# Masked cross-attention stage: the softmax sums and their reciprocals are taken before the product with the values, on other engines

## The chip, the cores and the metric

The kernel runs on one core of a Trainium2 chip. A core has five engines with a queue each, in order: TensorE (PE in the profile; its weight loads are shown as PEld), VectorE (DVE), ScalarE (ACT), GpSimd (POOL) and SyncE (SP, which here only starts transfers). They wait for each other through semaphores. The metric is the device time of one launch in microseconds, the median of several executions.

## The reference, cut to what matters

The model is a chain of six blocks on x of shape 64 x 64 x 256. Only the first one is touched. Its core, with 16 heads of 16 columns, 64 queries and 256 keys per batch element:

```python
def _L0_xattn_ref(query, keys, values, mask, Wq, bq, Wk, bk, Wv, bv, Wo, bo):
    q = (query @ Wq.T + bq).reshape(N, Lq, HEADS, HEAD_DIM).transpose(0, 2, 1, 3)
    k = (keys @ Wk.T + bk).reshape(N, Lk, HEADS, HEAD_DIM).transpose(0, 2, 1, 3)
    v = (values @ Wv.T + bv).reshape(N, Lk, HEADS, HEAD_DIM).transpose(0, 2, 1, 3)
    energy = jnp.einsum('bhqd,bhkd->bhqk', q, k)
    energy = jnp.where(mask[:, None, None, :] == 0, jnp.float32(-1e+20), energy)
    attention = jax.nn.softmax(energy / np.sqrt(HEAD_DIM), axis=-1)
    out = jnp.einsum('bhqk,bhkd->bhqd', attention, v)
    out = out.transpose(0, 2, 1, 3).reshape(N, Lq, EMBED)
    return out @ Wo.T + bo

x = x + _L0_xattn_ref(_layernorm(x, axis=-1), ctx_1024, ctx_1024, mask_BxS2_ik0, ...)
```

## The kernel before

The six blocks run one after the other, each as a stage with a barrier behind it. The first, `stage_masked_attention`, works on 32 units; a unit is two batch elements, that is 128 rows of x. Nothing schedules its work: each engine has one function `body(u, k, first, last)` that lists what it does in unit u, in order, and the engines meet at semaphores. The middle 28 units run in a hardware loop of two units per turn; k is the half of the double buffers.

The work is software-pipelined by hand. While unit u's probabilities are turned and multiplied with the values, the same body projects q, k and v of unit u+1 and normalises x of unit u+2.

- A unit has 8 **steps** t (two batch elements, `b`, of 4 steps). A step holds two tiles of probabilities of 128 x 256, each with two heads of 64 queries in the partitions.
- `scores(u, k, b)` on PE (L726 on) puts the negated scores of one batch element, 4 steps, into four PSUM banks. It waits until the minima of the batch element before have been read out of the banks (`min_found`).
- `find_min(u, k, t)` on DVE (L953 on) adds the mask table `shut` to two score tiles, writes them to `prob` and gives the minimum of each row. `exp(u, t)` on ACT (L881 on, L886) replaces the two tiles with exp(minimum - value).
- `turn_probs(u, t)` on PE (L743 on, L752) transposes the two tiles into the one bank `turn`; `copy_turned(u, t)` on ACT or DVE (L894, L976) takes them out to `probT`. The next step's transposes wait for that copy.
- `attend(u, k, j)` (L755 on, L770), four times in a unit, multiplies two steps' `probT` with the values (16 matmuls) and, for the softmax sums, with a tile of ones (16 more).
- `pick` on DVE (L1000 on) takes the right half of each pair of heads out of the bank, for the values and for the sums; `invert` (L1021) inverts the sums; `scale_o` on POOL (L621) multiplies; `project_o` on PE (L723) projects the result with W_o, and `finish` adds it to x.
- For unit u+1: `turn_ctx` transposes the context (two halves, PSUM banks `ring[0]` and `ring[1]`), `copy_ctx` on ACT and `ctx_lo` on DVE split it into a high and a low part, `project_q`, `project_k`, `project_v` multiply, `copy_q`/`q_lo`, `copy_k`/`k_lo` and `copy_v` take the results out, and `spread` on POOL lays q out by parity of the head. POOL also turns the mask into `shut` (`read_mask`), normalises x (`inverse_std`, `normalise`) and adds the output bias (`add_bias`).
- SP loads x, context and mask of a unit about two units ahead; it waits for the transposes and for `shut_ready` of an earlier unit.

## Time and profile before

| what | us |
|---|---|
| median of 3 runs (3189.9 to 3197.0) | 3190.78 |
| the profiled execution, its time | 3187.25 |
| its span, first to last instruction | 3185.5 |
| masked stage within the span, about | 0 to 654 |
| thirty units of it, from the first to the 31st `scores(u, k, 1)` | 585.36 |

The profile is of one execution. A row of a timeline gives the start of a group of like instructions in us from the span's start, how long it was busy, and in brackets how long the engine had been idle and who ended that. The start of the next row on an engine is often earlier than the end of the last, since an engine takes an instruction in while it finishes the one before; so the cost of an instruction in a dense stretch is the distance of the starts. A line such as L886 is a line of the kernel printed above.

### The profile page before, as it was taken

The page shows a single profiled execution, that of the slowest core. Times are in us where ns is not written, and L with a number is a line of the kernel's source. Part 1 is how long each engine was busy: PE and PEld are TensorE (multiplying, and loading weights), DVE is VectorE, ACT ScalarE, POOL GpSimd, SP SyncE. Part 2 cuts the span into 40 slices and gives each one's busy share as a digit, 9 for nine tenths or more (in the row PEclk, how much of TensorE's full clock was granted, in tenths as well). Part 3 has the DMA queues.
Part 4 walks back from the last instruction along what each step waited for, and adds up shares of the span by engine and source line. Part 5 has one row for each costly group of instructions (what it writes and reads, how often), then busy time and mean ns, then how long its engine had stood idle before and what let it go on. Part 6 is the DMA issues. An engine that isn't in the chain of part 4 may idle for free. (4 is left out here: it accounts for less than half of the span.)

```text
span 3185.5 us, 88343 instructions
## 1 busy us (share of the span) xinstructions
PE 3017.8 (95%) x34369; PEld 2466.6 (77%) x34369; DVE 2186.4 (69%) x5188; ACT 2009.2 (63%) x3697; POOL 941.1 (30%) x812
## 2 busy tenths in 40 slices
PE   8999999979999999999979999999999999799999
PEld 7888888857877877877868888788788787564798
DVE  5777777766666666666644788778778877567543
ACT  5777777757767767677743677676666766332444
POOL 3444444337656555555630000000000000111210
PEclk9999999989999999999989999999999999899899
DMA  2111111237888888888885111111111110552000
GB/s 86 47 46 46 46 46 46 57 52 128 151 141 150 151 137 146 152 145 148 156 188 173 35 42 49 55 42 49 56 42 42 54 36 19 179 163 77 7 21 27
DMA packets 643036, 273.37 MB, mean 86 GB/s; under 512 B 549387, under 2 KB 617952, under 8 KB 642736
## 3 DMA queue, kind: packets, MB, share of 16 engines
q1 hardware_dynamic: 613168, 225.13, 33.6%
q10 hardware_dynamic: 29568, 44.05, 4.2%
q8 instruction: 212, 3.47, 0.5%
q14 instruction: 88, 0.72, 0.1%
HBM read 113.37 MB, written 21.50 MB: 42 GB/s over the span
## 5 line engine op out<-in xcount | busy, mean ns | idle before, releaser
L1310 POOL TENSOR_TENSOR front_parts<-wide_prob,front_parts 128x1024 f16<-128x1024 f32 x256 | 549.1, 2146 | 377.5 <-ACT front_parts L1536 318.6
L1629 DVE TENSOR_REDUCE wide_row_max<-wide_score 128x1 f32<-128x1024 f32 x256 | 312.6, 1221 | 167.4 <-PE wide_score L1348 166.5
L1348 PE MATMUL wide_score<-wide_kT,wide_qT 128*128 128x512 f32 x1536 | 414.3, 405 | 4.9 <-ACT wide_prob L1524 3.3
L1524 ACT ACTIVATE wide_prob<-wide_score,wide_neg_max 128x1024 f32<-128x1024 f32 x256 | 285.2, 1114 | 157.3 <-DVE wide_neg_max L1632 151.0
L886 ACT ACTIVATE mask_prob<-mask_prob,mask_row_min 128x256 f32<-128x256 f32 x512 | 232.0, 503 | 161.7 <-DVE mask_row_min L966 161.7
L1348 PEld LDWEIGHTS wide_score<-wide_kT,wide_qT 128*128 128x128 f32 x1536 | 277.5, 190 | 66.0 <-issue 8.9
L1536 ACT ACTIVATE front_parts<-wide_prob 128x1024 f16<-128x1024 f32 x256 | 269.8, 1054 | 16.8 <-ACT wide_prob L1524 8.3
L2472 DVE TENSOR_REDUCE cell_row_max<-cell_score 128x8 f32<-128x512 f32 x192 | 131.0, 682 | 148.5 <-PE cell_score L2097 146.6
L117 POOL TENSOR_TENSOR cell_var_eps<-cell_mean_var,const_eps 128x4 f32<-128x4 f32 x8 | 1.6, 202 | 651.9 <-DVE cell_mean_var L111 651.9
L1364 PE MATMUL wide_turn<-front_probT,wide_v 128*128 128x256 f16 x1536 | 189.5, 273 | 2.5 <-DMA front_probT<-front_parts 2.5
L1364 PE MATMUL wide_pv<-front_probT,wide_v 128*128 128x256 f16 x1536 | 189.9, 273 | 0.5 <-DMA front_probT<-front_parts 0.5
L966 DVE CUSTOM_DVE_ANT_0 mask_prob<-mask_score,mask_shut 128x256 f32<-128x256 f32 x512 | 188.0, 419 | 0.0
L1364 PEld LDWEIGHTS wide_turn<-front_probT,wide_v 128*128 128x128 f16 x1536 | 140.6, 98 | 50.0 <-issue 35.6
L1364 PEld LDWEIGHTS wide_pv<-front_probT,wide_v 128*128 128x128 f16 x1536 | 140.4, 98 | 47.3 <-issue 32.6
L2133 PE MATMUL cell_acc<-cell_node,cell_w 128*128 128x512 f32 x576 | 159.8, 413 | 13.2 <-issue 7.0
L2300 ACT ACTIVATE cell_v<-cell_score 64x256 f32<-64x256 f32 x384 | 145.5, 379 | 35.6 <-PE cell_score L2082 25.5
L752 PE MATMUL mask_turn<-const_ident,mask_prob 128*128 128x128 f32 x1024 | 157.2, 276 | 9.7 <-ACT mask_probT L894 9.4
L1623 DVE SCALAR_TENSOR_TENSOR front_x_all<-wide_misc,wide_inv_sum,front_x_all 128x256 f32<-128x256 f32 (+1 forms) x256 | 112.0, 478 | 68.9 <-PE wide_misc L1375 68.9
L2082 PE MATMUL cell_score<-cell_w,cell_node 128*128 128x256 f32 x1152 | 151.3, 288 | 5.5 <-DVE cell_node L2419 4.0
L2155 PE MATMUL cell_acc<-cell_oT,cell_w 128*128 128x512 f32 x576 | 145.7, 402 | 10.8 <-DVE cell_oT L2419 10.8
L2082 PEld LDWEIGHTS cell_score<-cell_w,cell_node 128*128 128x128 f32 x1152 | 142.6, 193 | 9.4 <-issue 5.7
L2059 PE MATMUL cell_score<-cell_node,cell_w 128*128 128x512 f32 x576 | 147.1, 402 | 1.7 <-DVE cell_prob L2475 1.7
(364 smaller groups left out, 6845.6 us busy)
## 6 DMA issues: line engine op xcount, KB each, us to landing
cell_w_stage<-cell_weights ACTq DMA_DIRECT2D x24, 768.0 KB, 6.1
mask_ctx<-in_ctx SPq DMA_DIRECT2D x32, 512.0 KB, 3.9
ctx_ctx<-in_ctx SPq DMA_DIRECT2D x32, 512.0 KB, 4.2
mask_mask<-in_mask_BxS_ik SPq DMA_DIRECT2D x32, 256.0 KB, 4.0
front_probT<-front_parts SPq DMA_TRANSPOSE x512, 3.2
cell_w_stage<-in_L_ffn_We ACTq DMA_DIRECT2D x24, 256.0 KB, 2.7
cell_w_stage<-in_L_ffn_Wo ACTq DMA_DIRECT2D x24, 256.0 KB, 3.1
front_x_all<-in_x SPq DMA_DIRECT2D x32, 128.0 KB, 2.0
```

The lines of the kernel that those rows point to most:

```text
L752: mm = pe.transpose(turn[:, (i * KT + kt) * P:(i * KT + kt + 1) * P], prob[:, b, s * 2 + i, kt * P:(kt + 1) * P], ident[:, :])
L886: ins = act.activation(prob[:, b, p, :], prob[:, b, p, :], ACT.Exp, bias=row_min[:, b, p:p + 1], scale=-1.0)
L966: ins = dve.tensor_tensor_reduce(prob[:, b, p, :], score[p % ROW][:, p // ROW * CTX:(p // ROW + 1) * CTX], shut[:, k, b].rearrange("p t r ...
L1310: pool.tensor_tensor(parts[:, s % 2, LO, :], prob[:, s % 2, :], parts[:, s % 2, HI, :], ALU.subtract).then_inc(part_lo, 1)
L1348: mm = pe.matmul(score[:, s % 2, half * 512:(half + 1) * 512], qT[:, u_par, a, s * P:(s + 1) * P], kT[:, par, b, half * 512:(half + 1) * 5 ...
L1364: mm = pe.matmul(pv_banks[hf][:, :], v[:, par, a, kb, :], probT[:, u_par, hf, :, b, kb, :], start=(kb == 0 and i == 0), stop=(kb == KB - 1 ...
L1524: act.activation(prob[:, s % 2, :], score[:, s % 2, :], ACT.Exp, bias=neg_max[:, s % 2:s % 2 + 1], scale=SHARP, accum_out=row_sum[:, u_par ...
L1536: act.activation(parts[:, s % 2, HI, :], prob[:, s % 2, :], ACT.Copy).then_inc(part_hi, 1)
L1629: dve.tensor_reduce(row_max[:, one], score[:, s % 2, :], AX.X, ALU.max).then_inc(max_found, 1)
L2059: mm = pe.matmul(dst[:, :], weight(a, fused_at(f), ih, half(oh)), src[:, b, ih, :], start=(j == 0 and ih == 0), stop=(j == 2 and ih == DH ...
L2082: mm = pe.matmul(score[2 + pair][:, s * D:(s + 1) * D], v_src[:, a, ih, half(2 * pair + s)], weight(b, fused_at(2), ih, slice(0, D)), star ...
L2133: pe.matmul(acc[oh][:, :], weight(a_, EDGE_AT, ih, half(oh)), src[:, b_, ih, :], start=(j == 0 and ih == 0), stop=False)
```

## The change

It is confined to the masked stage. The product with the ones goes, and so do the sums' part of `pick`, the reciprocal of a whole 128 x 256 tile and `scale_o`. `exp` gets an accumulator output, so that ACT leaves the sum of each row in `row_sum`; `invert(u, t)` on DVE inverts the two sums of a step; `scale_probs(u, t)` on POOL multiplies the step's two tiles of probabilities by them in place; and `turn_probs` waits for that instead of for the exponential. `pick` writes straight into `oT`, which has two halves now. The order of each engine's work in a unit is new: the minima and exponentials of four steps of a batch element stand together, `scores(u, k, 1)` goes ahead of the second `turn_ctx`, `scores(u+1, 1-k, 0)` ahead of `turn_probs(u, 6)`, the reading of the mask and the spreading of q are cut in two, and the copy of step 6 goes from ACT to DVE. On POOL `scale_probs` is new and `scale_o` is gone; the body becomes:

```diff
+        def scale_probs(u, t):
+            b, s = t // PER_BATCH, t % PER_BATCH
+            pool.wait_ge(inv_ready, u * STEPS + t + 1)
+            two = slice(s * 2, s * 2 + 2)
+            pool.tensor_tensor(prob[:, b, two, :], prob[:, b, two, :], inv_sum[:, b, two].unsqueeze(2).to_broadcast([P, 2, CTX]), ALU.mult)\
+                .then_inc(prob_scaled, 1)
...
         def body(u, k, first, last):
+            scale_probs(u, 1)
             if not last:
-                read_mask(u + 1, 1 - k)
-            if not first:
-                scale_o(u - 1)
+                read_mask(u + 1, 1 - k, 0)
+            scale_probs(u, 2)
+            scale_probs(u, 3)
             if not last:
-                spread(u + 1, 1 - k)
-                if has_second(u):
-                    inverse_std(u + 2)
-                    normalise(u + 2, k)
+                read_mask(u + 1, 1 - k, 1)
+            scale_probs(u, 4)
+            if not last:
+                spread(u + 1, 1 - k, HI)
+            scale_probs(u, 5)
+            if not last:
+                spread(u + 1, 1 - k, LO)
+            scale_probs(u, 6)
+            if not last and has_second(u):
+                inverse_std(u + 2)
+                normalise(u + 2, k)
+            scale_probs(u, 7)
+            if not last:
+                scale_probs(u + 1, 0)
             add_bias(u, k)
```

PE's `turn_probs` and `attend`, and ACT's `exp`:

```diff
-            pe.wait_ge(exp_done, g + 1)
+            pe.wait_ge(prob_scaled, g + 1)
...
-            for what in (VALUE, SUM):
-                at = (what * DH + hf) * P
-                for kt in range(KT):
-                    for r in range(ROW):
+            for kt in range(KT):
+                for r in range(ROW):
...
-                ins = act.activation(prob[:, b, p, :], prob[:, b, p, :], ACT.Exp, bias=row_min[:, b, p:p + 1], scale=-1.0)
+                ins = act.activation(prob[:, b, p, :], prob[:, b, p, :], ACT.Exp, bias=row_min[:, b, p:p + 1], scale=-1.0,
+                                     accum_out=row_sum[:, b, p:p + 1])
```

On DVE:

```diff
+        def invert(u, t):
+            b, s = t // PER_BATCH, t % PER_BATCH
+            two = slice(s * 2, s * 2 + 2)
+            dve.wait_ge(exp_done, u * STEPS + t + 1)
+            dve.reciprocal(inv_sum[:, b, two], row_sum[:, b, two]).then_inc(inv_ready, 1)
...
         def body(u, k, first, last):
             copy_turned(u, 0)
-            find_min(u, k, 3)
+            invert(u, 2)
             if not first:
-                pick(u - 1, 1)
-                invert(u - 1)
+                pick(u - 1, 1 - k, 1)
             if not last:
-                for h in range(DH):
-                    ctx_lo(u + 1, h)
+                ctx_lo(u + 1, 0)
             find_min(u, k, 4)
+            invert(u, 3)
+            if not last:
+                ctx_lo(u + 1, 1)
+            if not last and has_second(u):
+                ln_stats(u + 2, k)
             find_min(u, k, 5)
+            invert(u, 4)
+            find_min(u, k, 6)
             if not last:
                 q_lo(u + 1)
-            find_min(u, k, 6)
+            invert(u, 5)
+            find_min(u, k, 7)
             copy_turned(u, 4)
             if not last:
                 k_lo(u + 1, 1 - k, 0)
-            pick(u, 0)
-            find_min(u, k, 7)
+            invert(u, 6)
             if not last:
                 k_lo(u + 1, 1 - k, 1)
-            if not last and has_second(u):
-                ln_stats(u + 2, k)
+            invert(u, 7)
+            pick(u, k, 0)
             if not first:
                 finish(u - 1, 1 - k)
             if not last:
-                for t in range(3):
-                    find_min(u + 1, 1 - k, t)
+                find_min(u + 1, 1 - k, 0)
+            copy_turned(u, 6)
+            if not last:
+                find_min(u + 1, 1 - k, 1)
+                invert(u + 1, 0)
+                find_min(u + 1, 1 - k, 2)
+                find_min(u + 1, 1 - k, 3)
+                invert(u + 1, 1)
```

ACT's body:

```diff
         def body(u, k, first, last):
-            exp(u, 3)
             if not last:
                 copy_ctx(u + 1, 0)
             copy_turned(u, 1)
+            exp(u, 4)
             if not last:
                 copy_ctx(u + 1, 1)
             copy_turned(u, 2)
-            exp(u, 4)
+            exp(u, 5)
             copy_turned(u, 3)
-            exp(u, 5)
             if not last:
                 copy_q(u + 1)
+            exp(u, 6)
+            if not last:
                 copy_k(u + 1, 1 - k, 0)
-            exp(u, 6)
+            exp(u, 7)
             if not last:
                 copy_k(u + 1, 1 - k, 1)
             copy_turned(u, 5)
-            exp(u, 7)
-            copy_turned(u, 6)
             if not last:
                 exp(u + 1, 0)
+                exp(u + 1, 1)
                 copy_v(u + 1, 1 - k, 0)
             copy_turned(u, 7)
             if not last:
-                exp(u + 1, 1)
+                exp(u + 1, 2)
                 copy_v(u + 1, 1 - k, 1)
                 if has_second(u):
                     copy_x(u + 2)
-                exp(u + 1, 2)
+                exp(u + 1, 3)
```

ACT in unit 1, before. The names are tiles: `mask_ring0` and `mask_ring1` are the two banks with the context's halves, later k and v; L862 is `copy_ctx`, L894 `copy_turned`, L886 `exp`, L870 `copy_q`, L875 `copy_k`:

```order
L862 ACTIVATE mask_ctxT<-mask_ring0 128x512
L894 ACTIVATE mask_probT<-mask_turn 128x512
L862 ACTIVATE mask_ctxT<-mask_ring1 128x512
L894 ACTIVATE mask_probT<-mask_turn 128x512
L886 ACTIVATE mask_prob<-mask_prob,mask_row_min 128x256 x2
L894 ACTIVATE mask_probT<-mask_turn 128x512
L886 ACTIVATE mask_prob<-mask_prob,mask_row_min 128x256 x2
L870 ACTIVATE mask_qT<-mask_ring1,mask_bias 128x128 x2
L875 ACTIVATE mask_kT<-mask_ring0,mask_bias 128x512
```

The same place of ACT in the changed kernel (its lines stand 8 or 9 further on: L870 is `copy_ctx`, L903 `copy_turned`, L894 `exp`, L878 `copy_q`):

```order
L870 ACTIVATE mask_ctxT<-mask_ring0 128x512
L903 ACTIVATE mask_probT<-mask_turn 128x512
L894 ACTIVATE mask_prob,mask_row_sum<-mask_prob,mask_row_min 128x256 x2
L870 ACTIVATE mask_ctxT<-mask_ring1 128x512
L903 ACTIVATE mask_probT<-mask_turn 128x512
L894 ACTIVATE mask_prob,mask_row_sum<-mask_prob,mask_row_min 128x256 x2
L903 ACTIVATE mask_probT<-mask_turn 128x512
L878 ACTIVATE mask_qT<-mask_ring1,mask_bias 128x128 x2
L894 ACTIVATE mask_prob,mask_row_sum<-mask_prob,mask_row_min 128x256 x2
```

The exponential of step 4 now stands ahead of the copies of the second half of the context and of step 2, and that of step 5 ahead of the copy of step 3.

PE in unit 0, before, from step 0 to the projection of k (L752 is `turn_probs`, L684 `turn_ctx`, L738 `scores`, L770 `attend`, L692 `project_q`, L702 `project_k`):

```order
L752 MATMUL mask_turn<-const_ident,mask_prob 128x128 x4
L684 MATMUL mask_ring<-const_ident,mask_ctx 128x128 x4
L752 MATMUL mask_turn<-const_ident,mask_prob 128x128 x4
L684 MATMUL mask_ring<-const_ident,mask_ctx 128x128 x4
L738 MATMUL mask_score<-mask_kT,mask_q_diag 128x256 x24
L752 MATMUL mask_turn<-const_ident,mask_prob 128x128 x4
L770 MATMUL mask_heads<-mask_probT,mask_v 32x128 x8
L770 MATMUL mask_heads<-mask_probT,mask_ones 32x128 x8
L752 MATMUL mask_turn<-const_ident,mask_prob 128x128 x4
L692 MATMUL mask_ring<-mask_xnT,mask_wT 128x128 x4
L702 MATMUL mask_ring<-mask_ctxT,mask_w_kv 128x512 x6
```

The same place of PE in the changed kernel (L762 is `turn_probs`, L694 `turn_ctx`, L748 `scores`, L777 `attend`):

```order
L762 MATMUL mask_turn<-const_ident,mask_prob 128x128 x4
L694 MATMUL mask_ring<-const_ident,mask_ctx 128x128 x4
L762 MATMUL mask_turn<-const_ident,mask_prob 128x128 x4
L748 MATMUL mask_score<-mask_kT,mask_q_diag 128x256 x24
L694 MATMUL mask_ring<-const_ident,mask_ctx 128x128 x4
L762 MATMUL mask_turn<-const_ident,mask_prob 128x128 x4
L777 MATMUL mask_heads<-mask_probT,mask_v 32x128 x8
L762 MATMUL mask_turn<-const_ident,mask_prob 128x128 x4
L702 MATMUL mask_ring<-mask_xnT,mask_wT 128x128 x4
L712 MATMUL mask_ring<-mask_ctxT,mask_w_kv 128x512 x6
```

The scores of the second batch element moved ahead of the second half of the context, and the product with `mask_ones` is gone.

## Rows read from the trace of the kernel before

**Rows 1.** Busy time by stretch: thirty units, then the stage's end; columns as named.

```profile
core 0: us, PE busy (x) PEld busy (x) DVE busy (x) ACT busy (x) POOL busy (x), PEclk, DMA share, GB/s
31.17:616.53 585.36, 575.98 (x7977) 479.47 (x7976) 446.16 (x1648) 419.53 (x933) 243.17 (x329) 1.00 0.16 50
640.00:650.00 10.00, 6.25 (x116) 4.63 (x116) 5.29 (x15) 3.93 (x9) 0.00 (x0) 1.00 0.01 2
```

**Rows 2.** Groups by line, whole trace: busy us, mean ns; idle before.

```profile
L770 PE MATMUL mask_heads<-mask_probT,mask_ones 128*32 128x128 f32 x2048 | 79.4, 273 | 0.0
L1021 DVE RECIPROCAL mask_o<-mask_o 128x256 f32<-128x256 f32 x32 | 56.1, 1753 | 1.1
L621 POOL TENSOR_TENSOR mask_oT<-mask_o 128x256 f32<-128x256 f32 x32 | 23.5, 734 | 130.2 <-DVE mask_o L1021 130.2
```

**Rows 3.** Timeline of PE in one unit: start, busy us, group, idle before.

```profile
305.58 0.63 PE L752 MATMUL mask_turn<-const_ident,mask_prob 128*128 128x128 f32 x4 [0.19 <-ACT mask_probT L894]
306.14 0.64 PE L770 MATMUL mask_heads<-mask_probT,mask_v 128*32 128x128 f32 x16
306.60 0.62 PE L770 MATMUL mask_heads<-mask_probT,mask_ones 128*32 128x128 f32 x16
307.15 0.66 PE L752 MATMUL mask_turn<-const_ident,mask_prob 128*128 128x128 f32 x4
...
311.75 1.67 PE L702 MATMUL mask_ring<-mask_ctxT,mask_w_kv 128*128 128x512 f32 x6
...
316.39 0.98 PE L738 MATMUL mask_score<-mask_kT,mask_q_diag 32*128 32x256 f32 x24
```

**Rows 4.** Timeline of ACT in the same unit and the start of the next.

```profile
304.85 0.59 ACT L894 ACTIVATE mask_probT<-mask_turn 128x512 f32<-128x512 f32 x1
...
313.45 0.69 ACT L875 ACTIVATE mask_kT<-mask_ring,mask_bias 128x512 fp32r<-128x512 f32 x1
...
318.37 0.91 ACT L886 ACTIVATE mask_prob<-mask_prob,mask_row_min 128x256 f32<-128x256 f32 x2 [1.46 <-DVE mask_row_min L966]
...
320.14 0.90 ACT L886 ACTIVATE mask_prob<-mask_prob,mask_row_min 128x256 f32<-128x256 f32 x2
320.94 0.59 ACT L879 ACTIVATE mask_v<-mask_ring 128x512 f32<-128x512 f32 x1
321.42 0.39 ACT L858 ACTIVATE mask_xnT<-mask_ring 128x256 f32<-128x256 f32 x1
321.68 0.92 ACT L886 ACTIVATE mask_prob<-mask_prob,mask_row_min 128x256 f32<-128x256 f32 x2
```

**Rows 5.** Timeline of DVE in the same unit.

```profile
312.29 0.69 DVE L976 COPY mask_probT<-mask_turn 128x512 f32<-128x512 f32 x1
312.89 0.74 DVE L983 SCALAR_TENSOR_TENSOR mask_kT<-mask_ring,mask_bias,mask_kT 128x512 fp32r<-128x512 f32 x1
...
316.06 0.42 DVE L945 BATCH_NORM_STATS2 mask_stats<-front_x_all 128x6 f32 x1
...
316.71 0.42 DVE L1026 TENSOR_TENSOR front_x_all<-mask_ring,front_x_all 128x256 f32 x1
...
317.56 0.42 DVE L966 CUSTOM_DVE_ANT_0 mask_prob<-mask_score,mask_shut 128x256 f32<-128x256 f32 x1
...
318.25 0.42 DVE L966 CUSTOM_DVE_ANT_0 mask_prob<-mask_score,mask_shut 128x256 f32<-128x256 f32 x1
```

**Rows 6.** Timeline of ACT in the context stage: an exponential's accumulator read.

```profile
2791.48 0.19 ACT L2760 ACTIVATION_READ_ACCUMULATOR ctx_prob<-ctx_score,ctx_neg_max 128x1 f32 x1
2791.57 0.37 ACT L2743 ACTIVATE ctx_xnT<-ctx_turn 128x256 f32<-128x256 f32 x1
```

**Rows 7.** Groups by line: POOL products and a small reciprocal near to the new ones.

```profile
L612 POOL TENSOR_TENSOR mask_q_diag<-mask_qT,mask_parity 128x512 fp32r<-128x512 f32 x64 | 65.3, 1041 | 125.8 <-ACT mask_qT L870 125.8
L594 POOL TENSOR_TENSOR mask_xn<-mask_xn,mask_rstd 128x256 f32<-128x256 f32 x32 | 19.7, 615 | 2.5
L366 POOL TENSOR_TENSOR tail_ws_fc<-tail_wT_fc,tail_ws_fc 128x512 fp32r<-128x512 f32 x4 | 5.0, 1271 | 29.6 <-ACT tail_ws_fc L360 29.6
L1637 DVE RECIPROCAL wide_inv_sum<-wide_row_sum 128x1 f32<-128x1 f32 x256 | 40.4, 158 | 9.0 <-ACT wide_prob L1524 2.0
```

More of the change, by code:

```diff
@@ L717, in project_v, with project_o @@
             mm.then_inc(v_ready, 1)
[L719 to L721 removed]
+        def project_o(u, k):
+            pe.wait_ge(o_picked, (u + 1) * 4)
             for ih in range(DH):
[L723 removed]
+                mm = pe.matmul(ring[0][:, 0:D], oT[:, k, ih, :], wT[:, O, ih, :], start=(ih == 0), stop=(ih == DH - 1))
             mm.then_inc(y_mm, 1)
@@ L938, in _ @@
         exp(0, 2)
+        exp(0, 3)
         units(act, body)
@@ L1073, in _ @@
         ln_stats(1, 1)
-        for t in range(3):
-            find_min(0, 0, t)
+        find_min(0, 0, 0)
+        find_min(0, 0, 1)
+        invert(0, 0)
+        find_min(0, 0, 2)
+        find_min(0, 0, 3)
+        invert(0, 1)
         units(dve, body)
-        pick(UNITS - 1, 1)
-        invert(UNITS - 1)
+        pick(UNITS - 1, 1, 1)
         finish(UNITS - 1, 1)
```

103 lines of the change are left out of this document (43 added, 60 removed).

## The prediction, made before the changed kernel ran

> **What bounds the kernel now.** I read the views in this order: the busy time by stretch, to find the stage that the diff touches; the groups by line, for the price of what goes; the timelines of PE, ACT and DVE over one unit, for what each waits for and how far neighbours stand apart; and the groups of other stages, for the price of what comes. Thirty units take 585.36 us, 19.51 each, and PE is busy for 575.98 of them, 98% [rows 1]. Per unit DVE is busy for 14.9 us, ACT for 14.0, POOL for 8.1. PE waits once in a unit, 0.19 us at the transposes of step 2, for ACT's copy of step 1 [rows 3]. So PE's own queue sets the pace before, and whatever shortens it counts until another engine, or a chain that runs through several, is longer than what is left.
>
> **What PE loses.** The 16 products with the ones take 0.46 us, from the start of the product with the values to the start of the one with the ones [rows 3]; the next start is a little further off because the kind of matmul changes there, which it will do all the same. Four groups a unit: 1.84 us. That is also near the busy time of the group over all units, 79.4 us for 32 [rows 2], 2.5 a unit, of which a part overlaps its neighbours. I take the distance of starts. PE alone would then need 19.51 - 1.84 = 17.67 us a unit.
>
> **What the others gain and lose, as sums.** DVE loses the 1.75 us reciprocal [rows 2] and half of pick, and gains eight reciprocals of two columns, at most 0.16 each by the nearest row [rows 7], and the copy of step 6, 0.60 (the distance from the copy to the next start) [rows 5]: no more than before. ACT gains 16 accumulator reads. In the context stage such a read begins 0.09 before the next instruction [rows 6], so 16 x 0.09 = 1.4, less the copy of step 6, 0.48 [rows 4]: 14.9 a unit. POOL loses 0.73 [rows 2] and gains eight products of 128 x 512. The nearest row in shape is the product with a column repeated along the row, 615 ns for 256 columns; the one with 512 columns and a repeated operand takes 1041 [rows 7], and both lie on one line; two full operands of 512 columns take 1271. I take 1.04, since the new operand is a repeated column, and keep 1.27 as the other end. POOL: 8.1 - 0.7 + 8.3 = 15.7 us. No engine's sum reaches 17.67. The stage would gain the full 1.84 if the order allowed it.
>
> **Where the order does not allow it.** The new order makes a ring: a chain of work that starts at the exponential of step 4 in one unit and ends at the same in the next. ACT now has exp(u, 4) ahead of the copy of the second context half and of copy_turned(u, 2). exp(u, 4) needs find_min(u, 4), which needs scores(u, k, 1), which PE starts only after step 1. PE, meanwhile, goes on to the second context half, steps 2 and one attend, 2.65 us from the start of the scores at most (0.98 and three groups of about 0.56) [rows 3], and then stands before turn_probs(u, 3), since the bank `turn` is not copied. The copy comes after 1.17 (start of scores to start of the minimum, DVE being free [rows 3, 5]), 0.81 (minimum to exponential [rows 4, 5]), 0.99 for the exponential (0.81 between the starts of a pair and the next instruction [rows 4], and two reads), 0.48 for the context copy, and 0.73 (start of a copy to the start of the transposes that wait for it [rows 3, 4]): 4.18 us. PE waits about 1.5 us there, once a unit. The exponentials are what the wait is queued behind; before, no exponential stood between these copies.
>
> The full ring, each link from a distance of starts:
> exp 4 to the context copy 0.99; copy and hand-over to DVE 0.63 (0.59 for a copy of this shape and 0.04, about as from the end of project_k to its copy [rows 3, 4]); ctx_lo 0.60 (as the copy of the same shape [rows 5]); ln_stats, which now stands ahead of find_min(u, 5), 0.65 [rows 5]; minimum to exponential 0.81; exp 5 0.99, ahead of copy_turned(u, 3); that copy to turn_probs(u, 4) 0.73; transposes to attend 0.56, attend to project_k 0.55 [rows 3]; project_k to copy_k 1.70 [rows 3, 4]; copy_k to k_lo 0.69 and 0.04; k_lo 0.74 and 0.14 to the scores of the next unit [rows 3 to 5]. Sum 9.82.
> From these scores: 1.17 to the minimum; find_min(u+1, 0) 0.69 (two starts of pairs [rows 5]), copy_turned(u, 6) 0.60; minimum of step 1 to its exponential 0.81; then ACT has no gap: exp 1 0.99, copy_v 0.48, copy_turned 0.48, exp 2 0.99, copy_v 0.48, copy_x 0.26, exp 3 0.99 [rows 4], together 4.67; copy of the first context half 0.63, ctx_lo 0.60, minimum of step 4 to its exponential 0.81. Sum 9.98.
> The ring is 19.80 us, longer than PE's 17.67 and 0.29 longer than the unit before. What ends last there is an exponential or a minimum by turns, and PE waits for both.
>
> **The rest, and the sum.** POOL's other pieces and SP's loads keep their order; the mask's second half comes later in the unit, and SP's load that waits for it is for a unit further on, so I price it at nothing; the cover is that distance. The first step has one product on POOL more before it, also at nothing: it is once in the launch. At the end of the stage nothing covers the reciprocal, scale_o and the last two groups with the ones: 1.75 + 0.73 + 0.92 = 3.4 us less [rows 2, 3]. The sum: 31 x 0.29 = +9.0, less 3.4, is **+5.6 us**. The profiled execution has 3187.25 us, 3.5 below the median of the runs shown; on it the sum gives 3192.9, on the median 3196.4. I forecast 3196 and, since each of some twenty links may be off by 0.01 in one direction, 0.2 us a unit, give this case 3190 to 3203.
>
> **Rivals.**
> POOL ends the chain (slower). If a scaling takes 1.27, steps 5, 6 and 7 are each 0.23 later, in a row on POOL's queue, and behind them the spread of q and the normalising of x: turn_probs(u, 7) comes up to 0.7 later. In the ring ACT reaches the copy of step 7 at 1.17 + 1.29 + 0.81 + 0.99 + 0.48 = 4.74 us from the scores; PE could have turned it at about 0.98 + 0.56 + 0.55 + 1.67 + 0.63 = 4.4, with v taken like a half of k [rows 3]. So POOL decides only from some 0.3 us on; between nothing and 31 x 0.7 = 22 us. Half of that: 3207. For it: POOL goes from 8.1 to 15.7 us of a unit in a queue that waits for ACT and DVE in between. Against it: the row of 1041. Links that hand over slower than I took belong here too.
> The accumulator reads cost less (faster). If they hide behind the next exponential, five exponentials of the ring are 0.18 shorter each, 0.9 a unit: 31 x (0.29 - 0.90) - 3.4 = -22: 3168. For it: in the rows no exponential follows a read directly. Against it: the 0.09 that each read stands ahead of its successor [rows 6].
> PE stays the bound (faster): 31 x -1.84 - 3.4 = -60: 3130. For it: no engine's sum reaches 17.67. Against it: the wait of 1.5 us follows from the order alone. The Trainium skill (Perfetto Trace Analysis, "Identifying the Most-Contended Engine") has the engine with the highest occupancy optimised first, and by that this case would be the likely one; the timelines here speak against it.
> That PE's clock falls with the new waits I price at nothing: with PE busy for 6.25 us of 10 the granted clock was 1.00 [rows 1].
>
> **How the numbers follow.** The forecast has 0.50, POOL 0.25, cheaper reads 0.18, PE the bound 0.07. About 0.2%, 6.4 us, is what a measurement of this kernel can tell from no change. Of the forecast 0.40 lies within that and 0.10 above; POOL's 0.25 is slower; of the cheap reads 0.14 is faster and 0.04 within; PE's 0.07 is faster. So faster 0.21, same 0.44, slower 0.35. The range goes from 3176, which leaves out PE as the bound and the lower half of the cheap reads (together some 0.16), to 3218, the end of POOL's case.
>
> **What would show it.** A unit of 19.8 us in the steady stretch; a wait of about 1.5 us on PE before the third transposes after the scores, ended by ACT's copy; a shorter one before the fourth; ACT without idle time from exp 1 to the first context copy; starts of an exponential's pair and the next instruction 0.99 apart; POOL busy for 15.7 us, a scaling at 1.04. It is wrong if PE shows no wait at step 3, if the wait there is ended by POOL's product, or if the unit is under 19.3.

## The result, and the profile after the change

The changed kernel takes 3200.40 us, median of 20 runs (3196.53 to 3205.51), beside 3195.12 us for the kernel before in the same sessions (20 runs, 3189.49 to 3197.71). The ratio is 1.0019, with a 95% interval of 1.0013 to 1.0026: about 6 us slower, within the 0.2% that the prediction called no change. The forecast of 3196 us and +5.6 us was near; what the experiments say of its reasons is another matter, below. The profiled execution has 3202.88 us, 15.6 more than that of before. Of this the masked stage holds 6.35: from the first scores to the end of the last finish it runs from 22.24 to 658.01 us, 635.8, and before from 24.59 to 654.01, 629.4. The rest of the 15.6 lies in stages that the change doesn't touch, and the medians don't show it.

The first row below is the steady stretch of the changed kernel (from the scores at 28.87 us on, some thirty units), the other two the end of the stage; columns as in [rows 1].

```profile
28.87:623.90 595.03, 528.12 (x6089) 424.61 (x6088) 406.18 (x1774) 440.36 (x1386) 465.16 (x542) 1.00 0.16 49
...
641.00:646.17 5.17, 2.77 (x50) 2.02 (x49) 3.01 (x20) 3.90 (x14) 2.92 (x4) 0.95 0.00 0
646.17:652.75 6.58, 6.58 (x49) 4.72 (x49) 2.96 (x9) 2.42 (x9) 3.41 (x4) 0.52 0.01 2
```

PE is busy for 89% of the steady stretch, where [rows 1] have 98%; POOL for 78%, where it had 42%. Next, PE's timeline over one unit, from the second scores of unit u to those of unit u + 1 (start, busy us, group, idle before).

```profile
305.90 0.98 PE L748 MATMUL mask_score<-mask_kT,mask_q_diag 32*128 32x256 f32 x24
306.81 0.66 PE L694 MATMUL mask_ring<-const_ident,mask_ctx 128*128 128x128 f32 x4
307.31 0.60 PE L762 MATMUL mask_turn<-const_ident,mask_prob 128*128 128x128 f32 x4
307.84 0.64 PE L777 MATMUL mask_heads<-mask_probT,mask_v 128*32 128x128 f32 x16
310.22 0.63 PE L762 MATMUL mask_turn<-const_ident,mask_prob 128*128 128x128 f32 x4 [1.74 <-ACT mask_probT L903]
310.69 1.06 PE L702 MATMUL mask_ring<-mask_xnT,mask_wT 128*128 128x128 f32 x8
311.50 1.63 PE L712 MATMUL mask_ring<-mask_ctxT,mask_w_kv 128*128 128x512 f32 x6
313.29 0.63 PE L762 MATMUL mask_turn<-const_ident,mask_prob 128*128 128x128 f32 x4 [0.16 <-ACT mask_probT L903]
313.85 0.64 PE L777 MATMUL mask_heads<-mask_probT,mask_v 128*32 128x128 f32 x16
314.42 1.68 PE L712 MATMUL mask_ring<-mask_ctxT,mask_w_kv 128*128 128x512 f32 x6
...
317.85 0.98 PE L748 MATMUL mask_score<-mask_kT,mask_q_diag 32*128 32x256 f32 x24 [0.35 <-DVE mask_kT L993]
...
325.81 0.98 PE L748 MATMUL mask_score<-mask_kT,mask_q_diag 32*128 32x256 f32 x24
```

The 0.46 us of the ones behind each L777 group, which [rows 3] have, are gone. In their place stand 1.74 us ahead of the transposes of step 3 (at 310.22), ended by ScalarE's copy of step 2 (L903), 0.16 ahead of those of step 4 (at 313.29), and 0.35 ahead of the scores. The prediction and the expectations call these two the third and the fourth transposes. ScalarE over the same unit says why the copy is late:

```profile
308.02 0.51 ACT L894 ACTIVATE mask_prob<-mask_prob,mask_row_min 128x256 f32<-128x256 f32 x1 [0.97 <-DVE mask_row_min L976]
308.44 0.18 ACT L894 ACTIVATION_READ_ACCUMULATOR mask_prob<-mask_prob,mask_row_min 128x1 f32 x1
308.53 0.49 ACT L894 ACTIVATE mask_prob<-mask_prob,mask_row_min 128x256 f32<-128x256 f32 x1
308.93 0.19 ACT L894 ACTIVATION_READ_ACCUMULATOR mask_prob<-mask_prob,mask_row_min 128x1 f32 x1
309.02 0.57 ACT L870 ACTIVATE mask_ctxT<-mask_ring 128x512 fp32r<-128x512 f32 x1
309.50 0.58 ACT L903 ACTIVATE mask_probT<-mask_turn 128x512 f32<-128x512 f32 x1
311.57 0.51 ACT L894 ACTIVATE mask_prob<-mask_prob,mask_row_min 128x256 f32<-128x256 f32 x1 [1.49 <-DVE mask_row_min L976]
...
327.86 0.51 ACT L894 ACTIVATE mask_prob<-mask_prob,mask_row_min 128x256 f32<-128x256 f32 x1 [0.97 <-DVE mask_row_min L976]
```

ScalarE stands still for 0.97 us in front of exp(u, 4), then for 1.49 in front of exp(u, 5). Behind them in its queue are copies whose input comes meanwhile: PE starts the context half at 306.81, the transposes of step 2 at 307.31 and those of step 3 at 310.22, and the copies of all three wait until the exponentials are through. It is a queue that waits with ready work behind the waiting instruction. Exponential to exponential, 308.02 to 327.86, the unit is 19.84 us.

### The profile page after: what moved, and what is told of

It is laid out like the page before. It is cut to its first block and busy times, and to the rows that moved or that the text cites. A ratio compares the mean times of both kernels' runs of the same rounds, so it can differ in the third digit from the quotient of the medians.

```text
span 3201.2 us, 85396 instructions
## 1 busy us (share of the span) xinstructions
PE 2973.7 (93%) x32321; PEld 2412.8 (75%) x32321; DVE 2142.1 (67%) x5316; ACT 2030.3 (63%) x4177; POOL 1176.0 (37%) x1035
## 3 DMA queue, kind: packets, MB, share of 16 engines
q8 instruction: 208, 3.41, 0.5%
## 5 line engine op out<-in xcount | busy, mean ns | idle before, releaser
L894 ACT ACTIVATE mask_prob<-mask_prob,mask_row_min 128x256 f32<-128x256 f32 x512 | 255.8, 504 | 162.7 <-DVE mask_row_min L976 162.7
L618 POOL TENSOR_TENSOR mask_prob<-mask_prob,mask_inv_sum 128x512 f32<-128x512 f32 x256 | 266.5, 1042 | 96.9 <-DVE mask_inv_sum L1027 94.6
L762 PE MATMUL mask_turn<-const_ident,mask_prob 128*128 128x128 f32 x1024 | 158.7, 278 | 61.1 <-ACT mask_probT L903 59.8
L762 PEld LDWEIGHTS mask_turn<-const_ident,mask_prob 128*128 128x128 f32 x1024 | 115.1, 141 | 92.9 <-POOL mask_prob L618 80.9
```

The lines of the kernel that those rows point to most:

```text
L618: pool.tensor_tensor(prob[:, b, two, :], prob[:, b, two, :], inv_sum[:, b, two].unsqueeze(2).to_broadcast([P, 2, CTX]), ALU.mult)\
L762: mm = pe.transpose(turn[:, (i * KT + kt) * P:(i * KT + kt + 1) * P], prob[:, b, s * 2 + i, kt * P:(kt + 1) * P], ident[:, :])
L894: ins = act.activation(prob[:, b, p, :], prob[:, b, p, :], ACT.Exp, bias=row_min[:, b, p:p + 1], scale=-1.0, accum_out=row_sum[:, b, p:p + 1])
```

## Experiments

Differences are taken by the ratios to the kernel before (times 3195 us), since the medians of before differ by up to 3.6 us between sessions. "A unit" is the mean distance between second scores over 29 units of the steady stretch; the kernel before has 19.51, the change 19.76 (49.09 to 622.07 us). "The end of the stage" is the time from the last scores to the end of the last `finish`: 19.2 us before, 17.0 in the change. Both are read from one trace of each kernel.

**ScalarE's copies first.** Two exponentials on ScalarE move behind the copies that stood behind them.

```diff
             copy_turned(u, 1)
-            exp(u, 4)
             if not last:
                 copy_ctx(u + 1, 1)
             copy_turned(u, 2)
-            exp(u, 5)
+            exp(u, 4)
             copy_turned(u, 3)
+            exp(u, 5)
```

> The changed kernel with only ScalarE's order mended: the copy of the second context half and copy_turned(u, 2) stand ahead of exp(u, 4), copy_turned(u, 3) ahead of exp(u, 5); all else as in the change. Ring theory (the exponentials ahead of the copies are what PE waits for): PE's waits of 1.7 us before the third transposes and of 0.16 us before the fourth lose that cause. What is late next at the third transposes is the scaled probabilities of step 3: scores to the minimum 1.20, find_min(u, 4) 0.69, the reciprocal that stands behind it 0.24 with its hand-over, the product on POOL about 1.18 with its hand-over: 3.3 us after the start of the scores, where PE is free at 2.5. A wait of about 0.8 us ended by POOL is left, so a unit of 19.8 - 0.9 - 0.15 = 18.8 us: 31 x 1.0 = 32 less, about 3168 us. Rival, PE alone is the bound once the copies are early: 17.7 to 17.9 us a unit, about 3137 us. Rival, POOL or the accumulator reads set the unit and the wait of 1.7 us only stands in their shade: no change, 3200 us, and the wait moves to another place of the unit.

Measured: 3160.08 us, ratio 0.9882 (0.9861 to 0.9904), 44 us under the change; a unit of 18.44, which is 1.32 or 31 x 1.32 = 41 us less. PE's timeline:

```profile
310.35 0.98 PE L748 MATMUL mask_score<-mask_kT,mask_q_diag 32*128 32x256 f32 x24
...
313.62 0.66 PE L762 MATMUL mask_turn<-const_ident,mask_prob 128*128 128x128 f32 x4 [0.69 <-POOL mask_prob L618]
...
314.92 1.63 PE L712 MATMUL mask_ring<-mask_ctxT,mask_w_kv 128*128 128x512 f32 x6
316.38 0.60 PE L762 MATMUL mask_turn<-const_ident,mask_prob 128*128 128x128 f32 x4
```

The transposes of step 3 start 3.27 us behind the scores, as expected, and what ends the wait is POOL's product; in the change it is 4.32. The gain is larger than I expected, since a place behind it gave more: project_k to the transposes of step 4 is 1.46 here and 1.79 in the change, 0.33 where I had counted only the 0.16 shown as a wait. (Units are longer and shorter by turns, 18.57 and 18.30 here, 19.89 and 19.62 in the change, so single units of two kernels are not to be set side by side.) So the order of ScalarE's queue alone turns the change from a loss of 6 us to a gain of 38.

**No sums.** The exponentials' accumulator output only in the first unit.

```diff
-                                     accum_out=row_sum[:, b, p:p + 1])
+                                     accum_out=None if positive(u) else row_sum[:, b, p:p + 1])
```

> The changed kernel with the sums left out: the exponentials have no accumulator output behind the first unit, whose sums are then used by all units (so the result is not the reference's); reciprocals and products are still issued. Ring theory word for word (five pairs of exponentials on the ring, each 0.18 us longer by two reads of 0.09): 0.9 us a unit less, 31 x 0.9 = 28, about 3172 us. Second theory, seen in the trace of the change: from scores(u+1, 0) to scores(u+1, 1) PE's own queue takes 7.96 us, and the minimum comes 1.20 behind, as long to within 0.1 us as the way over ScalarE (exp 1 to the context copy, ctx_lo, minimum); then only exp 4 and exp 5 count, and behind them PE's own queue from the third transposes on: 0.3 to 0.45 us a unit less, 10 to 14 us, about 3188 us. Rival, the sums are not on the path: no change, 3200 us.

Measured: 3177.77 us, ratio 0.9944 (0.9923 to 0.9964): 24 us under the change. A unit is 19.14, 0.62 less (31 x 0.62 = 19 us), and the end of the stage 13.9 us, 3.1 less. Neither number was right, and the timeline shows both reasons at work. A pair of exponentials now takes 0.82:

```profile
572.42 0.91 ACT L894 ACTIVATE mask_prob<-mask_prob,mask_row_min 128x256 f32<-128x256 f32 x2 [1.06 <-DVE mask_row_min L976]
573.24 0.57 ACT L870 ACTIVATE mask_ctxT<-mask_ring 128x512 fp32r<-128x512 f32 x1
```

The exponentials of steps 4 and 5 give 2 x 0.18 in full: from exp 4 to the scores of the next unit it is 9.39 in the mean of two neighbouring units, where the change has 9.74. The three in ScalarE's dense half would give 0.54 more, but there PE's own queue lies closely below: from these scores to the next exp 4 it is 9.69 and 9.81 by turns, where the change has 10.01 in every unit. That is 0.26 of the 0.54, and the sum is 0.62. In the change ScalarE's half was thus longer than PE's by about 0.3 us and not by 0.1, as I wrote in the second theory.

**A short product on GpSimd.** 2 x 64 columns are scaled in place of 2 x 256 (the code is cut at `inv_sum[...]`).

```diff
-            pool.tensor_tensor(prob[:, b, two, :], prob[:, b, two, :], inv_sum[...].to_broadcast([P, 2, CTX]), ALU.mult)
+            pool.tensor_tensor(prob[:, b, two, 0:64], prob[:, b, two, 0:64], inv_sum[...].to_broadcast([P, 2, 64]), ALU.mult)
```

> The changed kernel with the products on GpSimd cut from 2 x 256 to 2 x 64 columns (most of the probabilities stay unscaled, so the result is not the reference's). POOL loses some 0.7 us a product, 5 to 6 us a unit. Ring theory: PE waits for ScalarE's copies and not for the products, so no change beyond 0.1 us a unit: 3197 to 3201 us. Rival, POOL's queue sets the unit (its waits for weight loads of probabilities in the trace, 66.6 us in all, are real): at least those 66.6 us / 30 = 2.2 us a unit go, about 3135 us.

Measured: 3199.05 us, ratio 1.0009 (0.9999 to 1.0018); the interval meets that of the change, and a unit is 19.76 as there. POOL falls from 391.8 to 267.6 us busy of 500, and PE's wait for ScalarE's copy is what it was:

```profile
PE mask_turn L762 <- ACT mask_probT L903: 46.6, 49, 1.7
```

(waits of 100 to 600 us: line, releaser, us in total, times, longest; the change has 46.4.) POOL is not on the path.

**A longer product on GpSimd.** One sum of a column more ahead of each product (the last line is cut).

```diff
             two = slice(s * 2, s * 2 + 2)
+            pool.tensor_tensor(more[:, t:t + 1], mhalf[:, 0:1], mhalf[:, 0:1], ALU.add)
             pool.tensor_tensor(prob[:, b, two, :], ...
```

> The changed kernel with one more instruction on GpSimd ahead of each product, behind the wait for the reciprocal: a sum of one column, 0.2 us in the trace of the change, so each product ends 0.2 us later and POOL has 1.6 us more in a unit. This measures how far POOL is from the path. The prediction has POOL deciding from 0.3 us at step 7 on. POOL's queue from the upper half of q through steps 5, 6, the normalising and step 7 then comes three times 0.2 us later at step 7: 0.6 less 0.3, 0.3 us a unit, 31 x 0.3 = 9 us more than the change, about 3210 us. Rival, POOL has that much in hand: no change, 3200 us. Rival, POOL is on the path already, in full: 3 to 4 x 0.2 us a unit, 19 to 25 us, about 3222 us.

Measured: 3198.62 us, ratio 1.0022 (1.0012 to 1.0032): no change, where I expected 9 us; a unit is 19.79. The instruction stands 0.15 ahead of its product, so step 7 is 3 x 0.15 = 0.45 later, and PE begins to wait for it:

```profile
306.12 0.66 PE L764 MATMUL mask_turn<-const_ident,mask_prob 128*128 128x128 f32 x4 [0.16 <-POOL mask_prob L620]
```

So POOL had 0.45 - 0.16 = 0.3 us in hand at step 7, the point that the prediction gave; and the 0.16 cost next to nothing, since PE's half of the ring has some 0.3 to spare there.

**The product with ones put back** as work that nobody reads: 16 matmuls of a ones tile behind each group at L777 (the tile and its filling are left out here).

```diff
+            at = (DH + hf) * P
+            for kt in range(KT):
+                for r in range(ROW):
+                    p = hf * ROW + r
+                    mm = pe.matmul(heads[r * ROWS:(r + 1) * ROWS, at:at + P], ones[:, :],
+                                   probT[:, p // 2, p % 2, kt, :], start=(kt == 0), stop=(kt == KT - 1))
```

> The changed kernel with the product with ones put back on PE, 16 matmuls of 0.46 us behind each of the four products with the values, into unused columns; nobody reads them. This prices what the removal is worth within the new order. If PE is the bound throughout: 4 x 0.46 = 1.84 us a unit, 31 x 1.84 = 57, about 3257 us. Ring theory with PE's queue as its second half: the first group of a unit is covered by the wait of 1.7 us, the other three stand on the ring (one between the fourth transposes and project_k, two between scores(u+1, 0) and scores(u+1, 1)): 3 x 0.46 = 1.38 us a unit, 43 us, about 3243 us. Ring theory as I predicted it, with ScalarE as its second half: only the group ahead of project_k counts, and of the other two what exceeds 0.1 us: 0.46 + 0.8, about 3240 us, hardly to be told from the second; if ScalarE had more than 0.9 us in hand there, only 0.46 x 31 = 14 us, about 3215 us.

Measured: 3231.05 us, ratio 1.0114 (1.0093 to 1.0135): 30 us above the change. A unit is 20.79, 1.03 more of the 1.84 put in. The wait at the transposes of step 3 shrinks from 1.74 and swallows its share:

```profile
575.26 0.63 PE L764 MATMUL mask_turn<-const_ident,mask_prob 128*128 128x128 f32 x4 [1.04 <-ACT mask_probT L911]
```

From exp 4 to the scores of the next unit it is 0.43 more, one group. From these scores to the next exp 4 it is 10.54 and 10.69 by turns, 0.60 more: two groups, 0.92, less what ScalarE's half had above PE's. It is the same 0.3 us again.

**The lesser edit on VectorE.** In the change, ln_stats goes behind find_min(u, 5).

```diff
-            if not last and has_second(u):
-                ln_stats(u + 2, k)
             find_min(u, k, 5)
+            if not last and has_second(u):
+                ln_stats(u + 2, k)
```

> The changed kernel with one link of the ring shortened: on VectorE ln_stats(u + 2) stands behind find_min(u, 5) and no longer ahead of it (0.56 us from its start to the minimum's in the trace of the change). ScalarE's order stays as in the change. Ring theory: exp(u, 5) and the copy of step 3 behind it come 0.56 us earlier, the fourth transposes of PE come earlier by that as far as PE's own queue lets them, which in that trace has project_k 1.48 us long and 1.79 to the transposes, so 0.31 us: 31 x 0.31 = 10 us less than the change, about 3190 us. The ring as I predicted it, every link in full: 31 x 0.56 = 17, about 3183 us. Rival, the exponential of step 5 and what stands ahead of it are not on the path: no change, 3200 us.

Measured: 3188.41 us, ratio 0.9982 (0.9972 to 0.9993): 12 us under the change, near the first theory's 10. A unit is 19.41, 0.35 less, 11 us; the full link of 17 is not to be had, because PE's own project_k (1.47 to the transposes of step 4, which no longer wait) lies in between. The end of the stage is 1.6 us shorter than in the change, of which more below.

**The change with its orders mended.** To the copies first, the reciprocal of step 3 ahead of find_min(u, 4) and ln_stats behind find_min(u, 5):

```diff
                 ctx_lo(u + 1, 0)
+            invert(u, 3)
             find_min(u, k, 4)
-            invert(u, 3)
             if not last:
                 ctx_lo(u + 1, 1)
+            find_min(u, k, 5)
             if not last and has_second(u):
                 ln_stats(u + 2, k)
-            find_min(u, k, 5)
```

> The kernel of copies_first (ScalarE's copies ahead of exponentials 4 and 5) with VectorE's order changed too: the reciprocal of step 3 stands ahead of find_min(u, 4), ln_stats behind find_min(u, 5). In the trace of copies_first PE waits 0.69 to 0.76 us before the third transposes for POOL's product of step 3, whose reciprocal waits for VectorE to get through find_min(u, 4). If so, the product starts some 1.3 us earlier, and the third transposes start 0.72 behind the start of copy_turned(u, 2): 313.17 rather than 313.62, 0.45 us a unit, 31 x 0.45 = 14 us less than copies_first, about 3146 us, and PE's wait there is 0.2 to 0.3 us, ended by ScalarE. Rival, what was won there is lost between project_k and the scores of the next unit, where PE waits 0.3 to 0.45 us for k's lower half: 3155 to 3160 us. ln_stats alone is not on the path here (the fourth transposes start without a wait): nothing.

Measured: 3144.11 us, ratio 0.9840 (0.9819 to 0.9860), 13 us under copies_first; a unit is 17.96, 0.48 less. As expected; PE's wait at the transposes of step 3 is 0.25 and ends with ScalarE again. On top of it, on PE:

```diff
-            attend(u, k, 1)
             if not last:
                 project_k(nxt, 1)
+            attend(u, k, 1)
```

> The kernel of copies_inv with one change on PE: project_k(u + 1, 1) stands ahead of attend(u, 1), so that the copy of k, its lower half and the scores that wait for both have 0.57 us more of PE's own work beside them. Ring theory: PE's wait of 0.31 to 0.45 us before the scores of the next unit goes, unless project_k itself then waits for q's lower half (it starts 0.57 us earlier): between nothing and 0.4 us a unit, most likely 0.2: 31 x 0.2 = 6 us less than copies_inv, about 3140 us, with PE busy for over 96% of the steady stretch. Rival, project_k waits for q by as much as the scores waited for k: equal to copies_inv.

Measured: 3141.99 us, ratio 0.9838 (0.9818 to 0.9858): not to be told from copies_inv by time. The wait for k is gone and one for q has come:

```profile
PE mask_turn L762 <- ACT mask_probT L903: 7.1, 28, 0.3
PE mask_ring L712 <- DVE mask_qT L993: 2.0, 13, 0.2
```

PE is busy for 482.71 of 500 us, a unit is 17.90 (50.49 to 569.50 us, 29 units). Both are 1.6% faster than the kernel before, some 51 us.

**Taking the work away in the old order.** These three start from the kernel before and ask what the two removals are worth there. The ones:

```diff
-            for what in (VALUE, SUM):
+            for what in ((VALUE,) if positive(u) else (VALUE, SUM)):
                 at = (what * DH + hf) * P
```

> The kernel before with the products with ones left out behind the first unit (all units then use sums of the first one, so the result is not the reference's); its order, VectorE's long reciprocal, scale_o and everything else stay. It shows what the removal alone is worth in the old order, where the exponentials stand behind the copies. PE as the bound: 1.84 us a unit less, 31 x 1.84 + 0.9 = 58 us, about 3137 us. Rival, the old order has its own wait close behind PE's queue (PE waits 0.19 us a unit there for ScalarE's copy already): half of it or less, 3165 us or more. Together with ones_back, which is the change without the removal (3231 us), it splits the change: if both halves are independent, the removal is worth as much here as there, 30 us, 3165 us.

Measured: 3195.91 us, ratio 1.0004 (0.9994 to 1.0015). Nothing of 1.84 us a unit! In the trace a unit is 19.42, 0.09 less. PE's busy time falls from 492.9 to 455.6 of 500 us, and nearly the whole of it turns into waits:

```profile
PE mask_turn L752 <- ACT mask_probT L894: 21.5, 53, 0.6
PE mask_ring L702 <- DVE mask_qT L983: 12.9, 25, 0.5
PE mask_score L738 <- DVE mask_kT L983: 5.5, 13, 0.4
PE mask_score L738 <- issue: 2.9, 12, 0.3
```

So beside PE's dense queue there was a ring through other engines, as long as the queue. VectorE's part of it is seen in the same trace:

```profile
304.33 1.75 DVE L1021 RECIPROCAL mask_o<-mask_o 128x256 f32<-128x256 f32 x1
306.00 1.22 DVE L980 TENSOR_TENSOR mask_ctxT<-mask_ring,mask_ctxT 128x512 fp32r<-128x512 f32 x2
307.15 0.42 DVE L966 CUSTOM_DVE_ANT_0 mask_prob<-mask_score,mask_shut 128x256 f32<-128x256 f32 x1
```

VectorE has no gap here: the lower half of the context and the minimum of step 4 (its scores start at 303.59) stand behind the long reciprocal, and behind them exp 4, q and the second half of k. The next two test this: the reciprocal cut to two columns, with the ones gone and with the ones kept.

```diff
-            dve.reciprocal(sums, sums).then_inc(inv_ready, 1)
+            dve.reciprocal(sums[:, 0:2], sums[:, 0:2]).then_inc(inv_ready, 1)
```

> The kernel before without the products with ones behind the first unit and with a reciprocal of two columns in place of 256 (other sums stay as they are, so the result is not the reference's): both of the works that the change takes off PE and VectorE, in the old order. before_no_ones gained nothing: its trace has PE waiting 0.61 us for the copy of step 1, 0.20 for that of step 2, 0.51 for q's lower half and 0.43 for k's, together the 1.75 us won, so another ring of 19.5 us lies beside PE's queue. Theory A, VectorE's dense stretch with the reciprocal of 1.75 us is that ring: it feeds ctx_lo, find_min(u, 4) and so q's lower half; ctx_lo is then bound by ScalarE's copy and comes some 0.95 us earlier, PE's wait of 0.51 for q goes, and the waits for the copies of steps 1 and 2 and for k stay, since they hang on the transposes of step 0 and on find_min(u, 7): about 0.5 us a unit, 16 us, 3178 us. Theory B, all four waits hang on that stretch: up to 1.75 us a unit, about 3140 us. Rival, the ring does not go through the reciprocal: no change, 3194 us.

> The kernel before with the products with ones kept and the reciprocal cut from 256 columns to two (so the result is not the reference's). If PE's queue and the ring through VectorE are of one length, 19.5 us, taking away from VectorE alone gains no more than PE's wait of 0.19 us a unit: between nothing and 6 us, 3188 to 3194 us. Rival, VectorE's stretch was the real bound and PE's 98% stood in its shade: over 0.5 us a unit, under 3178 us.

Measured: without both 3166.15 us, ratio 0.9912 (0.9897 to 0.9928), 28 us under the kernel before; with the short reciprocal alone 3185.65 us, ratio 0.9976 (0.9967 to 0.9986), 8 us under it. The one removal gives 0, the other 8, both together 28. The units in the traces say the same: 0.09 and 0.32 us less, and 1.05 less with both (18.46). PE's waits without both:

```profile
PE mask_turn L752 <- ACT mask_probT L894: 22.2, 55, 0.6
PE mask_score L738 <- DVE mask_kT L983: 4.7, 13, 0.4
```

The wait for q is gone and the others stay, as theory A had it; its 16 us were too few, since PE's project_q also comes closer to the transposes of step 3 (0.46 between their starts, from 315.24 to 315.70, where the trace without ones has 0.69) and is itself 0.1 shorter, which no wait shows.

The 8 us of the short reciprocal lie beyond my range of nothing to 6, and the traces say why. A unit falls from 19.51 to 19.19, by more than the 0.19 that [rows 3] show as a wait, and the end of the stage from 19.2 to 17.1. So the ring through the reciprocal was not level with PE's queue but 0.3 us a unit above what comes next. And the 0.19 was not its mark, for it is still there (first line, the trace with the short reciprocal; the trace of before has 5.0 us in 27 waits). The ring ended at the lower half of q, which the second half of project_k waits for. Before, VectorE is through with it at 311.69 (second line), and project_k starts at 311.75 [rows 3], 1.17 behind the start of the product with the values at 310.58. With the short reciprocal VectorE is through 0.74 ahead of project_k, which stands 1.01 behind that product (last three lines):

```profile
PE mask_turn L752 <- ACT mask_probT L894: 5.1, 27, 0.3
311.08 0.61 DVE L983 SCALAR_TENSOR_TENSOR mask_qT<-mask_ring,mask_bias,mask_qT 128x128 fp32r<-128x128 f32 x2 [2.08 <-ACT mask_qT L870]
306.69 0.61 DVE L983 SCALAR_TENSOR_TENSOR mask_qT<-mask_ring,mask_bias,mask_qT 128x128 fp32r<-128x128 f32 x2 [2.08 <-ACT mask_qT L870]
307.03 0.64 PE L770 MATMUL mask_heads<-mask_probT,mask_v 128*32 128x128 f32 x16
308.04 1.66 PE L702 MATMUL mask_ring<-mask_ctxT,mask_w_kv 128*128 128x512 f32 x6
```

No wait is marked at 311.75, since PE's product ends close before it; only the distance of the starts tells. Most of the rest of the 0.32 is at project_q, 0.92 long before and 0.81 with the short reciprocal.

## Why the prediction was right, and where it was not

**The ring was right, link by link.** I had 9.82 us from exp 4 to the scores of the next unit and 9.98 from there to exp 4: 19.80. The trace has 308.02 to 317.85, 9.83, and 317.85 to 327.86, 10.01. The mean unit is 19.76, and from the first to the last scores the stage is 8.6 us longer, predicted 9.0. ScalarE had no idle time from exp 1 to the context copy (321.15 to 325.81, 4.66; predicted 4.67), and POOL was busy for 15.5 us a unit, predicted 15.7. copies_first shows that this order is the cause: undone, 44 us go. Single links were off in both directions: ln_stats 0.56 and not 0.65, k's lower half to the scores 1.00 in this unit and not 0.88, the second scores to the minimum of step 4 1.31 and not 1.17 (VectorE was still busy with the context's lower half, [rows 5] had it free).

**The wait** before the transposes of step 3 is 1.74 us, predicted 1.5; the exponential's pair with its reads 1.00, predicted 0.99; POOL's product 1.04, as predicted:

```profile
L618 POOL TENSOR_TENSOR mask_prob<-mask_prob,mask_inv_sum 128x512 f32<-128x512 f32 x256 | 266.5, 1042 | 96.9 <-DVE mask_inv_sum L1027 94.6
```

The Trainium skill (GPSIMD Engine Reference, section 3.1) has 2.6 cycles an element for an operation on two tensors. At the 1.2 GHz that the section reckons with, these alone are 1.11 us for 512 columns and 0.55 for 256 more, by my estimate; the 1.27 of the prediction holds some 0.16 an instruction besides, which it doesn't say. Two full operands agree, from 734 ns for 256 columns [rows 2] to 1271 for 512 [rows 7], 0.54. A repeated column doesn't, from 615 to 1041 ns [rows 7], 0.43, and the row of the same form was the better price.

**The POOL rival** (3207 us) is out by scale_short, and its deciding point of 0.3 us is right by scale_longer. **The cheaper reads** did not come, and their price was too high: I put 0.9 us a unit on them, and leaving them out altogether gave 0.62. The step that failed in this rival is the second half of the ring, which I led over ScalarE alone; PE's own queue runs beside it, some 0.3 us shorter.

**The end of the stage** was mis-sized: 3.4 us predicted, 2.2 measured (641.00 to 658.01 us after, 634.79 to 654.01 before, from the last scores to the end of the last finish). I priced a fall of PE's clock at nothing, since [rows 1] have 1.00 in a stretch with 6.25 us of 10 busy. It fell there, as the windows above show, and ln_later tells what that cost. Its last unit does the same work in the same order, and up to 5.2 us behind the last scores PE's starts are the same to 0.01 us, the waits of 1.56 and 0.84 among them. But its clock fell later and for half as long (the last section), and its end is 15.4 us, 1.6 shorter. At that the removals would have won 3.8, so the terms of the sum were near, and the clock accounts for the missing 1.2. This rests on one trace of each.

**What bounded the kernel before was read wrong.** "So PE's own queue sets the pace before, and whatever shortens it counts until another engine, or a chain that runs through several, is longer": the first half is refuted by before_no_ones, where 1.84 us a unit less on PE gave nothing. I had a sign of it and passed over it. [rows 3] have PE waiting 0.19 us at one place in every unit. In a steady rhythm a wait that comes back each unit, however short, says that the engine's queue alone is shorter than the rhythm, even at 98% busy, and that a saving on it is worth no more than the rings allow. It doesn't say where the ring runs: the 0.19 stayed when the reciprocal was cut and the unit fell by 0.32. I looked for rings only in the new order, not in the old one. The Trainium skill (Perfetto Trace Analysis, "Identifying the Most-Contended Engine") has the engine with the highest occupancy optimised first, and judges TensorE by its share of the peak rate and by the busy share of its weight loads, not of its matmuls; the weight loads are busy for 82% [rows 1], which is still the highest share. This case's runs speak against using that alone, with 0 us for 1.84 us a unit off PE, and 28 when VectorE, at 76%, lost its reciprocal too.

**Why the number came out all the same:** the sum went from the old unit's measured 19.51 to a ring worked out in full, so the 17.67 of PE's own queue entered it only as a bound that did not bind. The wrong step would have cost dearly in the rival "PE stays the bound" (3130 us), which rests on the 17.67. That figure itself was near, if anything a little long: the 19.51 that it was taken from holds the 0.19 and the 0.32 above, and with the orders mended the unit is 17.90 with some 0.3 us of waits left in it.

**Where the expected gain went**, by ratios: both removals are worth 28 us in the old order. The rest of the change (reads on ScalarE, products on POOL, and the moved minima, exponentials and copies) takes 34 us back. ScalarE's two exponentials behind its copies are worth 44, more than the 34, so something else in the rest of the change brings about 10 us, which wasn't taken apart; the reciprocal of step 3 ahead of find_min(u, 4) and ln_stats further back give 13 more.

## To carry to other kernels

Before pricing a removal, look for the waits that return in every round, even those of 0.2 us on an engine that is 98% busy, since they say that a ring sets the pace and not the queue. Then look for the ring: where an instruction starts right behind the end of another engine's work, even if no wait is marked there. A ring within a few per cent of the queue swallows the saving, and two bounds so close must be taken away together. When a saving fails to show, look first for an in-order queue that stands in front of a late input with ready work behind it; here two exponentials moved behind their copies on one engine were worth 44 us, more than both removals.

## What the runs showed of the hardware

PE's clock at the end of the stage. In the kernel before, the stretch from 634.79 to 646.42 us ran at a granted clock of 1.00 with PE busy for 8.49 of 11.63 us. After the change the stretch 641.00 to 646.17 has 2.77 of 5.17 busy, with waits of 1.56 and 0.84 us, and then the granted clock is 0.52, the lower of the two levels nearly throughout, for 6.58 us in which PE has work all the time:

```profile
644.70 0.63 PE L762 MATMUL mask_turn<-const_ident,mask_prob 128*128 128x128 f32 x4 [1.56 <-ACT mask_probT L903]
646.17 1.09 PE L762 MATMUL mask_turn<-const_ident,mask_prob 128*128 128x128 f32 x4 [0.84 <-ACT mask_probT L903]
647.18 1.08 PE L777 MATMUL mask_heads<-mask_probT,mask_v 128*32 128x128 f32 x16
```

A group of transposes and its successor stand 1.01 apart where the steady stretch has 0.56. In the steady stretch the wait of 1.74 us in every unit cost no clock (1.00). The kernel before had such a fall too, but at its very end: behind a wait of 4.06 us the last projection, from 651.56 us, ran at a granted clock of 0.54 and took 1.92 us. The same waits don't bring the same fall: in ln_later, with 1.56 and 0.84 us at the same places, the clock was 0.50 for 3.41 us, from 6.2 us behind the last scores, and in the change for 6.82, from 4.7 us behind them, and again for the last projection. That the waits made the clock fall here was not tried apart.

An accumulator read on ScalarE is shown as 192 ns in the mean, but moves its successor by 0.09 us only: a pair of exponentials takes 1.00 us with two reads and 0.82 without.
